# Decoder block: the first context product with the context as the stationary operand

**Profiler page.** How to read it: one execution, slowest core, us unless ns; L and a number is a source line. 1 busy time by engine, 2 the same in 40 slices (tenths; PEclk the granted TensorE clock), 3 DMA queues, 4 the chain that set the end, 5 groups by cost and what they waited for, 6 DMA issues and landing times. The chain is left out here.

```text
span 1646.7 us, 29690 instructions
## 1 busy us (share of the span) xinstructions
PE 1547.5 (94%) x10216; PEld 1238.2 (75%) x10216; DVE 845.7 (51%) x1610; ACT 785.8 (48%) x2039; POOL 225.9 (14%) x296
## 2 busy tenths in 40 slices
PE   5999999985999999999999987999999999999997
PEld 5888888873555555555555547999999999999997
DVE  6666666655555555555555435453544444435332
ACT  4555555555777767776777624432222222222211
POOL 1000000002322322232223212300000000000000
PEclk9999999996999999999999997999999999999999
DMA  5776666678999899989998753321111111111011
GB/s 147 244 234 214 213 218 215 194 247 224 265 276 266 246 266 276 267 247 262 276 270 247 237 145 102 103 68 36 29 33 32 31 30 31 32 31 41 1 41 31
DMA packets 163213, 262.02 MB, mean 159 GB/s; under 512 B 61682, under 2 KB 90482, under 8 KB 159934
## 3 DMA queue, kind: packets, MB, share of 16 engines
q1 hardware_dynamic: 163134, 260.97, 53.9%
HBM read 180.86 MB, written 80.08 MB: 158 GB/s over the span
## 5 line engine op out<-in xcount | busy, mean ns | idle before, releaser
L1455 ACT ACTIVATE arena<-p_ph,p_b_col 128x400 f32<-128x400 f32 x128 | 76.0, 594 | 391.7 <-PE p_ph L56 391.6
L1555 DVE TENSOR_TENSOR arena<-arena,p_pg 128x400 f32<-128x400 f32 x128 | 73.0, 570 | 317.4 <-ACT arena L1455 314.9
L1015 ACT ACTIVATE p_sc<-p_sc,p_nmax 100x100 f32<-100x100 f32 x512 | 185.4, 363 | 29.1 <-DVE p_nmax L1064 29.1
L54 PE MATMUL p_pout<-p_hg_hi,p_w_lo 128*128 128x400 f32 x512 | 183.7, 359 | 2.0 <-DVE p_hg_lo L1561 1.9
L56 PE MATMUL p_pout<-p_hg_hi,p_w_hi 128*128 128x400 f32 x512 | 177.0, 346 | 0.0
L55 PE MATMUL p_pout<-p_hg_lo,p_w_hi 128*128 128x400 f32 x512 | 176.9, 346 | 0.0
L1234 PE MATMUL p_px<-p_cn_raw,p_gt 128*100 128x512 f32 (+1 forms) x384 | 171.9, 597 | 0.5 <-ACT p_gt L1035 0.5
L1207 PE MATMUL p_pup<-p_ct_raw,p_xnt 128*100 128x360 f32 (+1 forms) x512 | 164.0, 473 | 0.0
L1207 PEld LDWEIGHTS p_pup<-p_ct_raw,p_xnt 128*100 128x100 f32 x512 | 82.9, 167 | 67.5 <-issue 6.3
L971 POOL TENSOR_TENSOR p_sc<-p_sc,p_rsum 100x400 f32<-100x400 f32 x128 | 107.2, 869 | 151.9 <-DVE p_rsum L1099 151.9
L1234 PEld LDWEIGHTS p_px<-p_cn_raw,p_gt 128*100 128x100 f32 (+1 forms) x384 | 62.0, 168 | 85.9 <-issue 85.9
(11 more groups left out here) (227 smaller groups left out, 3432.9 us busy)
## 6 DMA issues: line engine op xcount, KB each, us to landing
p_ct_raw<-in_ctx_t SPq DMA_DIRECT2D x32, 1444.0 KB, 6.3
p_cn_raw<-in_ctx_n SPq DMA_DIRECT2D x32, 1280.0 KB
rel_scratch<-p_rs SPq DMA_DIRECT2D x32, 1194.0 KB
p_xt<-rel_scratch SPq DMA_DIRECT2D x32, 600.0 KB
p_w_raw<-in_w SPq DMA_DIRECT2D x32, 256.0 KB, 2.7
q_scratch<-p_q SPq DMA_DIRECT2D x8, 800.0 KB, 5.1
k_scratch<-p_k SPq DMA_DIRECT2D x8, 800.0 KB, 7.9
mem_scratch<-p_w_raw SPq DMA_DIRECT2D x8, 800.0 KB, 3.6
```

The costliest lines, as they stand in the source:

```text
L54: nc.tensor.matmul(out, w[1], x[0], start=first, stop=False)
L1015: last = nc.scalar.activation(sc[:, h, :], sc[:, h, :], ACT.Exp, bias=nmax[:, h:h + 1], scale=SCALE, accum_out=sums[:, h:h + 1])
L1455: nc.scalar.activation(h[:, f % 2, :], p_h[f % 2][:, 0:GT], ACT.Gelu, bias=b1_col[:, f:f + 1]).then_inc(gelu_ok, 1)
L1555: nc.vector.tensor_tensor(h[:, f % 2, :], h[:, f % 2, :], p_g[:, 0:GT], ALU.mult).then_inc(mul_ok, 1)
```

**Timings so far.**

| | before |
|---|---|
| median of 3 runs | 1647.61 us |
| the profiled execution, its own time | 1648.48 us |
| its span | 1646.7 us |
| granted TensorE clock, mean over the span | 0.981 |
| TensorE matmul busy | 1547.5 us (94%) |
| TensorE weight load busy (overlaps matmul) | 1238.2 us (75%) |
| VectorE busy | 845.7 us (51%) |
| ScalarE busy | 785.8 us (48%) |
| GpSimd busy | 225.9 us (14%) |

**Reference program.**

```python
x = x + attention(layernorm(x), ...)          # x is 32 x 100 x 512, float32
x = x + _L0_xattn_ref(_layernorm(x), ctx_1024, ctx_1024)   # ctx_1024 is 32 x 722 x 512
x = x + ffn(layernorm(x), ...)                # 8 experts, 2 kept

def _L0_xattn_ref(x, w1, w2):
    h = jnp.einsum('eth,efh->etf', x, w1)     # per sequence: 100 x 512 times 512 x 722
    g = jax.nn.gelu(h, approximate=True)
    return jnp.einsum('etf,efh->eth', g, w2)  # 100 x 722 times 722 x 512
```

**Modification.** The first context product is turned around. For each of the six blocks of context positions (five of 128 and one of 82) the block of `ct_raw` is the weights, and the 100 columns of `xnt` stream. The result has context positions as rows, three blocks in each of the two banks. Gelu then writes `gt` itself, in three activations instead of two. The tile `g`, its six transposes and the three copies to `gt` are gone, and with them the waits that tied `p_xt` and `p_att` to those copies. The second product is the same. A sequence has 24 matmuls in the first product instead of 8.

```diff
@@ ScalarE, gelu of sequence i
-                            act.wait_ge(gt_ok, 2 * b)
-                        for n, cols in enumerate(halves):
-                            act.wait_ge(up_ok, 2 * b + n + 1)
-                            nc.scalar.activation(g[:, cols], p_up[n][0:T, 0:cols.stop - cols.start],
-                                                 ACT.Gelu_apprx_tanh).then_inc(gelu_ok, 1)
-                    b = i
-                    if there(b):
-                        act.wait_ge(gt_ok, 2 * b + 1)
-                        if after(b, 1):
                             act.wait_ge(dn_ok, b)
-                        nc.scalar.activation(gt[:, 0:4, :].rearrange("p c t -> p (c t)"), p_xt[:, 0:4 * T],
-                                             ACT.Copy).then_inc(gtev_ok, 1)
-                        act.wait_ge(gt_ok, 2 * b + 2)
-                        nc.scalar.activation(gt[:, 4, :], p_att[:, 0:T], ACT.Copy)
-                        nc.scalar.activation(gt[0:CR, CF, :], p_att[0:CR, T:2 * T], ACT.Copy).then_inc(gtev_ok, 1)
+                        act.wait_ge(up_ok, 2 * b + 1)
+                        nc.scalar.activation(gt[:, 0:HC, :].rearrange("p c t -> p (c t)"), p_up[0][:, 0:HC * T],
+                                             ACT.Gelu_apprx_tanh).then_inc(gelu_ok, 1)
+                        act.wait_ge(up_ok, 2 * b + 2)
+                        nc.scalar.activation(gt[:, HC:CF, :].rearrange("p c t -> p (c t)"), p_up[1][:, 0:(CF - HC) * T],
+                                             ACT.Gelu_apprx_tanh)
+                        nc.scalar.activation(gt[0:CR, CF, :], p_up[1][0:CR, (CF - HC) * T:(CC - HC) * T],
+                                             ACT.Gelu_apprx_tanh).then_inc(gelu_ok, 1)
@@ TensorE, attention(b)
-                    if after(b, 2):
-                        pe.wait_ge(gtev_ok, 2 * (b - 1))
+                    if after(b, 1):
+                        pe.wait_ge(sum_ok, b)
@@ TensorE, x1_t(b)
-                        pe.wait_ge(gtev_ok, 2 * b - 1)
+                        pe.wait_ge(xtev_ok, b)
@@ TensorE, up(b, par)
-                    for n, cols in enumerate(halves):
+                    for n in range(2):
                         scores_out(b + 2, n + 2)
                         if after(b, 1):
                             pe.wait_ge(gelu_ok, 2 * (b - 1) + n + 1)
-                        for c in range(DC):
-                            last = nc.tensor.matmul(p_up[n][0:T, 0:cols.stop - cols.start], xnt[:, c, :],
-                                                    ct_raw[par][:, c, cols], start=c == 0, stop=c == DC - 1)
+                        for m in range(HC):
+                            k = n * HC + m
+                            r = P if k < CF else CR
+                            for c in range(DC):
+                                last = nc.tensor.matmul(p_up[n][0:r, m * T:(m + 1) * T], ct_raw[par][:, c, k * P:k * P + r],
+                                                        xnt[:, c, :], start=c == 0, stop=c == DC - 1)
                         last.then_inc(up_ok, 1)
-
-                def gelu_t(b):
-                    for c in range(4):
-                        if c in (0, 2):
-                            pe.wait_ge(gelu_ok, 2 * b + 1 + c // 2)
-                        last = nc.tensor.transpose(p_xt[:, c * T:(c + 1) * T], g[:, c * P:(c + 1) * P], ident[0:T, 0:T])
-                    last.then_inc(gt_ok, 1)
-                    if there(b + 1):
-                        pe.wait_ge(sum_ok, b + 2)
-                    nc.tensor.transpose(p_att[:, 0:T], g[:, 4 * P:5 * P], ident[0:T, 0:T])
-                    nc.tensor.transpose(p_att[0:CR, T:2 * T], g[:, CF * P:C], ident[0:T, 0:T]).then_inc(gt_ok, 1)
@@ TensorE, down(b, par)
-                        if c in (0, 4):
-                            pe.wait_ge(gtev_ok, 2 * b + 1 + c // 4)
+                        if c in (0, HC):
+                            pe.wait_ge(gelu_ok, 2 * b + 1 + c // HC)
@@ TensorE, order of a step
-                                     (project, i + 1), (gelu_t, i)):
+                                     (project, i + 1)):
```

More of the change, by code:

```diff
@@ L819, in phase_mix @@
         xnt = sb("xnt", [P, DC, T])
-        g = sb("g", [T, C])
         cn_raw = [sb(f"cn_raw{n}", [P, CC, D]) for n in range(2)]
@@ L830, in phase_mix @@
         p_s = [p_x2, p_o, p_up[0], p_up[1]]
-        halves = (slice(0, CHALF), slice(CHALF, C))
+        HC = CC // 2
         p_n = [p_pt[0], p_pt[1], p_o, p_up[0]]
@@ L846, in phase_mix @@
         xt_ok, xtev_ok = s3("xt_ok"), s3("xtev_ok")
-        up_ok, gelu_ok, gt_ok, gtev_ok, dn_ok, x2_ok = (
-            s3(n) for n in ("up_ok", "gelu_ok", "gt_ok", "gtev_ok", "dn_ok", "x2_ok"))
+        up_ok, gelu_ok, dn_ok, x2_ok = (s3(n) for n in ("up_ok", "gelu_ok", "dn_ok", "x2_ok"))
         def after(b, n):
```

**Effect.** Run time went up by 0.52%.

| | before | after |
|---|---|---|
| median | 1648.44 us (5 runs, 1647.14 to 1650.15) | 1657.64 us (5 runs, 1653.81 to 1661.68) |
| ratio | | 1.0052, 95% interval 1.0040 to 1.0065 |
| span of the profiled execution | 1646.7 us | 1659.9 us |
| mean granted TensorE clock, profiled execution | 0.981 | 0.974 |
| mean granted clock over the runs with a record of it | 0.980 (9 and 11 runs, of the two later comparisons) | 0.977 (5 runs) |

The kernel became 0.52% slower, 9.2 us by the medians. The profiled execution, 1661.68 us, is the slowest of the five, so its span is not set against that of before as a whole; what follows is read from single steps.

The account below looks back on a forecast made before the run. TensorE was taken to set the pace; 1648.44 us before, plus 7 us over 32 sequences for the longer first product, less 1 us at the end, gave 1653.5 us, range 1628 to 1680 us.

Parts of the forecast that it names:

- The product is longer because weight loads pace it: First context product: 128-column loads take 0.111 us a record, so 5.14 us instead of 4.93, +7 us over 32 sequences.
- the slower rival: First context product: weight loads overlap worse, at 0.128 us a record, and the time is near 1679 us.
- The removed transposes save nothing in a full step: Behind the output projection: the six transposes stand in TensorE's wait for x1, so removing them gives almost nothing.
- The last step gets shorter: Last steps, without a projection: removing transposes and copies saves perhaps 1 to 2 us in all; 1 us was counted.
- That removing the six transposes costs nothing: Pause behind the projection: taking the transposes out was given almost no effect in a full step, and no cost.

Follow-up runs that it names:

- the two later comparisons: The kernel before, measured again beside two later sets of follow-up runs: 1650.96 us and 1649.08 us median.
- the repeated profile: The changed kernel measured once more as it is, against the kernel before: 1658.25 us median, ratio 1.0057.

**Why the prediction was right, and where one step of it missed.**

The change turned the first context product around (context blocks as weights, 100 tokens streaming) and dropped six transposes and three copies a sequence. The forecast was 6 us slower. Measured were 9.2 us, a ratio of 1.0052 (1.0040 to 1.0065). The main cause was named rightly: the turned product is longer, 5.24 us a sequence instead of 4.93 us, though it streams fewer columns. Some 3 us more, from TensorE's clock, were not foreseen.

**The product is longer because weight loads pace it: right, with its size.** It was said that a record with 100 columns would cost 0.088 us by its stream, but 0.111 us where 128 columns of weights are loaded, so that the product takes 5.14 us instead of 4.93. The trace after has 5.24 us: 0.112 to 0.114 us a record with 128-column loads and 0.086 us with 82-column loads, at the same 100 streamed columns. That was worked out from a difference of two load durations (167 ns for 100 columns, 189 ns for 128) and not from a duration itself, which also holds time that overlaps with the record before. The size owes something to luck: 0.79 ns a column gives 0.101 us for 128 columns, where 0.105 us was written, and the few ns between records were a guess. (The time given for the slower rival, 1679 us at 0.128 us a record, comes out near 1675 us by the same sum.) With each matmul cut into two of 50 columns, so that the loads double and the columns stay, the product took 10.19 us at full clock, against 10.0 us by the loads and 6.4 us if they were hidden; at the same 50 streamed columns its records were 0.112 us apart with 128-column loads and 0.073 us with 82-column loads. The Trainium skill, "TensorE: Matmul & The Clock Gate", section "LDWEIGHTS (loading the stationary operand)", has the load time go with the number of columns, at 1.2 columns a ns; by that figure a 128-column load is 107 ns, an estimate, and the trace with 112 to 114 ns a record agrees to within 5 to 7 ns. The steady step grew from 18.32 to 18.55 us, 0.22 to 0.23 us; 32 times that are 7 us, the largest part of the 9.2 us. (The product alone grew by 0.31 us; the stretch from the scores behind the projection to the next transposes of `xn`, 2.42 us instead of 2.51 us, gives the rest back.)

**The removed transposes save nothing in a full step: right.** They stood where TensorE waits for VectorE's x1 anyway. With six transposes put back at this place into the changed kernel the step stayed at 18.55 us; with them taken out of the kernel before it stayed at 18.33 us. Placed ahead of the projection instead, where there is no pause, the same six made the step 0.52 us longer.

**The last step gets shorter: right.** Before, 1.80 us lay between the end of the last first product and the second product that needs it (the transposes and a copy); after, the last first product starts at 988.08 us and the second product follows it without a gap at 993.21 us. With the longer product that leaves some 1.5 us of gain, where 1 us was given. The gain is read from this gap and not seen at the end of the execution: from the last transposes of `xn` to the end it is 678.8 us before and 679.1 and 676.8 us in two profiles after, since falls of the clock lie in that stretch in each.

**That removing the six transposes costs nothing: wrong, and this step failed.** They kept TensorE's clock up, although nothing was held up by them. Without them TensorE's wait for x1 grew from 0.3 to 0.8 us a step, and behind such pauses the granted clock falls in some steps to 0.50 (1.2 GHz), for about 3.4 us, at 1.67 us a fall. Why it falls in one step and not in the next, with the same pauses, is open. The number that shows it: the kernel before, with its transposes taken out and nothing else of the change, got slower, 1.0044 times (1.0027 to 1.0062), with the undisturbed step the same, four full steps of the profile 1.65 us longer, and a mean clock of 0.975 instead of 0.980. The changed kernel with six transposes of a constant tile in the pause had its clock back, 0.980 over six runs instead of 0.977 over two times five; its time was +6.0 us to before (1.0038, 1.0023 to 1.0052) instead of +9.2 us (1.0052 and, repeated, 1.0057). The intervals of these ratios overlap, so the share of 3 us rests on clocks and steps as well, not on the times alone. In the profiles, with 0.8 us of wait for x1 full steps had 2 and 1 falls (the changed kernel, twice), 4 (the kernel before without its transposes) and 4 (six transposes ahead of the projection); with 0.3 us, in the kernel before and in the changed one with six transposes in the pause, they had none. Six more transposes per step at another place didn't help: the clock stayed at 0.975, with falls in full steps. The Trainium skill, in the same page's section "Part 1: The HAM clock gate", describes a gate that follows how busy TensorE has recently been and has two levels; the falls here agree in their levels, 1.00 and 0.50, and those in full steps in coming behind the pauses. In the kernel with its matmuls cut in two the clock also fell while TensorE showed as busy without a break.

**A term that the prediction did not have: the first step of the mix.** It grew by 1.83 us (15.53 to 17.36 us; 18.10 us in the repeated profile), 1.6 to 2.3 us beyond the 0.23 us of a steady step. There the clock is low when the turned product begins and stays low into it, 6.8 to 10.2 us in all in the four profiles with the turned product and 3.4 us in the two with the old one (one execution each). The kernel before without its transposes doesn't show it (15.44 us), and the changed kernel with transposes put back does (18.28 us), so it goes with the turned product and not with the emptier pause. No run isolates it.

So the measured 9.2 us are about 7 from the product, -1.5 from the last step, some 2 from the first step, and 1.7 to 3.3 from one or two falls in full steps; these sum to 9 to 11 us, and the falls vary from one execution to the next. Such sums are good to some 2 us: the same one for the kernel with the transposes put back, without falls in full steps, gives 8 us where 6.0 us were measured. Where the pipeline fills and drains, falls come in every kernel, before too, and add to the scatter. That the times of the kernel without its transposes rose by 6.8 us in the mean, about what four falls cost, fits; the count of falls was seen in one execution only.

**What to carry to other kernels.**

Before a matmul is turned around so that fewer columns stream, count its records times the larger of the two, stream and weight load, and take the load per column from the difference of two load records or, better, from the spacing of records that differ in their loads alone: here the first gave 0.79 ns a column, the second (0.112 - 0.073) / 46, or 0.85 ns. Here 2,400 streamed columns per sequence instead of 2,888 made the product 6% longer, since each record loads 128 columns for 100 that stream. And work in the shadow of a wait may still be worth something: ask of every removal from a pause how long TensorE now stands still, and look at the granted clock behind it and in the first step of a pipeline.

**What was not expected of the hardware.**

TensorE's clock can fall while the engine shows as busy without a break. With the product cut into halves of 50 columns, 96 records at 0.106 us on average, the granted clock went from 1.00 to 0.50 between 871 and 872 us, some 5 us into the product, and stayed there until 885 us, some 13 us, though both matmul and weight load had shown as fully busy since 867 us. With the halves rejoined (48 records at 0.109 us) no fall was seen inside the product in a full step; only in the first step of the mix did a low clock run on into it. The cut kernel's mean clock was 0.893, and that cost it some 170 us beyond its longer product.
